# A transformer block with adaptive norm: attention scores from two-part queries and keys, two heads at a time

### Which function is being tuned?

```python
mod = (silu(c) @ wmod).reshape(2, 6, 1, 256)          # sa, ca, ga, sb, cb, gb
ga, gb = (2 * (g >= 0) - 1) * maximum(abs(g), 0.25)   # both gates
h = layernorm(x) * (1 + ca) + sa                      # x: (2, 2048, 256)
q = (h @ wq.T)  # 16 heads of 16;   k, v: 4 groups of 16, one for each 4 heads
att = softmax(where(causal, -inf, q @ k.T / 4))       # causal, 2048 x 2048 per head
x = x + ga * ((att @ v) @ wo.T)
h = layernorm(x) * (1 + cb) + sb
x = x + gb * (relu(h @ W1 + b1) @ W2 + b2)            # 256 -> 1024 -> 256
```

### Which lines change?

Queries and keys are cut into two parts of type float32r instead of three of bf16; three products of parts (48 rows, and two with the maximum) are stacked. Even heads lie on partitions 0 to 49, odd heads on 64 to 113, and keys on both. A step of one head is one matmul with all 128 columns of weights; the planner takes two heads together, one of each side, each with a bank of its own. The "middle" steps (a copy on ScalarE, a subtraction on GpSimd) fall away. In the opening, the gates and the first chunks' projections are ordered anew.

```diff
-Q_PARTS = (0, 0, 0, 1, 1, 2)
-K_PARTS = (0, 1, 2, 0, 1, 0)
+Q_PARTS = (0, 1, 0)
+K_PARTS = (0, 0, 1)
 ROWS = len(Q_PARTS) * HD
 SHIFT_ROWS = ROWS + 2
+SIDES = 2
+SIDE = P // SIDES
+PAIRS = GH // SIDES
-RING = 3
+RING = 4
...
     if step[0] == "scores":
-        return columns(step[1], step[3])
+        return columns(step[1], step[3]) / SIDES
...
+def form_of(step):
+
+    if step[0] in ("scores", "max"):
+        return "sides"
+    return "narrow" if step[0] == "values" or step[0] == "fill" and step[1] in ("wo", "down") else "full"
...
-        change = CHANGE if step[0] in PE_STEPS and self.full != is_full(step) else 0
+        change = CHANGE if step[0] in PE_STEPS and self.form != form_of(step) else 0
...
+    def on_side(self, side, width, ready):
+
+        if side == 0:
+            self.begun = max(self.pe, ready + WEIGHTS)
+        self.pe = self.begun + 16 + 0.415 * width
+        return self.pe + PE_LATENCY
...
         fitted.append(queues[q].pop()[1])
         model.take(fitted[-1])
+        if fitted[-1][0] in ("scores", "max"):
+            fitted.append(queues[q].pop()[1])
+            assert side_of(fitted[-1]) == 1
+            model.take(fitted[-1])
...
-        return [("max", c, g, m, i, k) for m in range(GH) for i in range(CT) for k in range(local(c) + 1)]
+        return [("max", c, g, SIDES * pair + side, i, k) for pair in range(PAIRS) for i in range(CT)
+                for k in range(local(c) + 1) for side in range(SIDES)]
...
-    intro += fill("xT", 0, DH) + fill("kv", 0, 1) + fill("q", 0, 1) + stats("ln1", 1)
-    intro += [("middle", "kv", 0, 0), ("middle", "q", 0, 0)] + fill("q", 0, DH)[1:] + fill("v", 0, 1)
-    intro += [("middle", "q", 0, 1)] + stats("xn1", 1) + fill("xT", 1, DH)
-    intro += fill("mod", 0, 2)[1:] + fill("gate", 0, B) + [("gates",), ("split", "up")]
-
-    begin = fill("kv", 1, 1) + maxima(0, 0) + [("negmax", 0, 0), ("maxrows", 0, 0)] + fill("q", 1, 1)
-    begin += [("middle", "kv", 1, 0), ("middle", "q", 1, 0)] + fill("q", 1, DH)[1:] + fill("v", 1, 1)
-    begin += [("middle", "q", 1, 1)]
+    intro += fill("xT", 0, DH) + stats("ln1", 1) + fill("kv", 0, 1) + fill("q", 0, 1)
+    intro += fill("q", 0, DH)[1:] + fill("v", 0, 1)
+    intro += stats("xn1", 1) + fill("mod", 0, 2)[1:] + fill("gate", 0, B) + fill("xT", 1, DH) + [("gates",)]
+    intro += fill("kv", 1, 1)
+
+    begin = maxima(0, 0) + [("negmax", 0, 0), ("maxrows", 0, 0)]
+    begin += fill("q", 1, 1) + [("split", "up")] + fill("q", 1, DH)[1:] + fill("v", 1, 1)
...
-                    narrow(psum[:, bank_of[step], first:], k_stack[0:SHIFT_ROWS, g, slices(key_tile(c, j))],
-                           q_stack[0:SHIFT_ROWS, c % 2, GH * g + h, first:]).then_inc(s_scores, 1)
+                    rows = slice(side_of(step) * SIDE, side_of(step) * SIDE + SHIFT_ROWS)
+                    nc.tensor.matmul(psum[:, bank_of[step], first:], k_stack[rows, g, slices(key_tile(c, j))],
+                                     q_stack[rows, c % 2, PAIRS * g + h // SIDES, first:],
+                                     start=True, stop=True).then_inc(s_scores, 1)
...
-                    narrow(psum[:, bank_of[step], 0:wide], q_stack[0:ROWS, c % 2, GH * g + m, slices(i)],
-                           k_stack[0:ROWS, g, keys:keys + wide]).then_inc(s_max_ready, 1)
+                    rows = slice(side_of(step) * SIDE, side_of(step) * SIDE + ROWS)
+                    nc.tensor.matmul(psum[:, bank_of[step], 0:wide],
+                                     q_stack[rows, c % 2, PAIRS * g + m // SIDES, slices(i)],
+                                     k_stack[rows, g, keys:keys + wide],
+                                     start=True, stop=True).then_inc(s_max_ready, 1)
...
-                    nc.vector.tensor_tensor(rest[:, n, :], psum[:, bank, :], part[0][:, n, :],
+                    nc.vector.tensor_tensor(part[1][:, n, :], psum[:, bank, :], part[0][:, n, :].bitcast(F32),
                                             ALU.subtract).then_inc(done, 1)
```

More of the change, by code:

```diff
@@ L77 @@
 PIECES = {"wo": 2, "down": MT}
-GATE_STEPS = 5
+GATE_STEPS = 4
 PROBS = 3
+SCRATCH = 2
 SCALES = 6
@@ L128, in te_time, with side_of @@
     return 0
-def is_full(step):
-    return step[0] == "fill" and step[1] not in ("wo", "down")
+def form_of(step):
+    if step[0] in ("scores", "max"):
+        return "sides"
+    return "narrow" if step[0] == "values" or step[0] == "fill" and step[1] in ("wo", "down") else "full"
+def side_of(step):
+    return (step[4] if step[0] == "scores" else step[3]) % SIDES
 def max_width(step):
@@ L148, in __init__ @@
         self.done = {}
-        self.exps, self.frees = [], []
-        self.full = True
+        self.exps, self.frees, self.rows = [], [], 0
+        self.form = "full"
         self.drained = [0.0] * FILLS_ALONE
@@ L157, in get, with two_free @@
         return self.done.get(key, float("inf"))
+    def two_free(self):
+        return sorted(self.free.values())[1]
     def ready(self, step):
@@ L163, in ready @@
             u = self.number[(c, g, j)]
-            when = [min(self.free.values())] + (self.exps[-RING:][:1] if len(self.exps) >= RING else [])
+            when = [self.two_free()] + (self.exps[1 - RING:][:1] if len(self.exps) >= RING else [])
             if u >= PROBS:
@@ L181, in ready @@
             _, c, g, m, i, k = step
-            when = [min(self.free.values())] + (self.frees[-RING:][:1] if len(self.frees) >= RING else [])
+            when = [self.two_free()] + (self.frees[1 - RING:][:1] if len(self.frees) >= RING else [])
             if (m, i, k) == (0, 0, 0):
@@ L249, in take @@
         kind = step[0]
-        if kind in PE_STEPS and self.full != is_full(step):
+        if kind in PE_STEPS and self.form != form_of(step):
             self.pe += CHANGE
-            self.full = not self.full
+            self.form = form_of(step)
         ready = self.ready(step) if kind not in ("load", "load_raw", "load_mod", "load_back", "split", "ones", "gates", "scale") else 0
@@ L272, in take @@
             busy = width if step[5] < local(step[1]) else width + 80
-            self.frees.append(self.on_dve(busy, self.on_pe(0.423 * width, ready)))
+            self.frees.append(self.on_dve(busy, self.on_side(side_of(step), width, ready)))
             self.hold(step, self.frees[-1])
@@ L279, in take @@
             self.hold(step, self.frees[-1])
-            self.done[("row", *step[1:])] = self.frees[-1] + ROW_DMA
+            self.done[("row", *step[1:])] = self.frees[-1] + (ROW_DMA if self.rows else ROW_DMA_FIRST)
+            self.rows += 1
         elif kind in ("ln1", "ln2"):
@@ L290, in take @@
                     self.on_pool(2360, done)
[L291 to L294, removed]
         elif kind == "split":
@@ L364, in maxima @@
     def maxima(c, g):
-        return [("max", c, g, m, i, k) for m in range(GH) for i in range(CT) for k in range(local(c) + 1)]
+        return [("max", c, g, SIDES * pair + side, i, k) for pair in range(PAIRS) for i in range(CT)
+                for k in range(local(c) + 1) for side in range(SIDES)]
     def project(c):
-        steps = fill("kv", c, 1) + fill("q", c, 1) + [("middle", "kv", c, 0)]
-        return steps + fill("q", c, DH)[1:] + [("middle", "q", c, 0)] + fill("v", c, 1) + [("middle", "q", c, 1)]
+        return fill("kv", c, 1) + fill("q", c, DH) + fill("v", c, 1)
     def stats(kind, c):
@@ L436, in make_plan @@
         for s in window:
-            while steps and (asked + (max_width(steps[0]) + 64) / 2) / load <= spent / room:
-                asked += max_width(steps[0]) + 64
-                middle.append(steps.pop(0))
+            while steps and (asked + (max_width(steps[0]) + 64) * SIDES / 2) / load <= spent / room:
+                asked += SIDES * (max_width(steps[0]) + 64)
+                middle += steps[:SIDES]
+                del steps[:SIDES]
             middle.append(s)
@@ L539, in adaln_block @@
     negs = tally(steps("negmax"), 3)
-    negrows = tally(steps("maxrows"), DMA)
+    negrows = tally(steps("maxrows"), SIDES * DMA)
     lns = tally(lambda s: last_tile(s, "ln1", "ln2"), 3)
@@ L545, in adaln_block @@
     projections = tally(splits)
-    stacks = [tally(lambda s, n=n: splits(s) and column(s) == n, DMA * len(Q_PARTS)) for n in range(DH + 1)]
+    stacks = [tally(lambda s, n=n: splits(s) and column(s) == n, SIDES * DMA * len(Q_PARTS)) for n in range(DH + 1)]
     vTs = tally(lambda s: ends(s) and s[1] == "kv")
@@ L751, in _ @@
                     sp.wait_ge(s_row, 1)
-                    for r in range(ROWS, SHIFT_ROWS):
-                        sp.dma_start(k_stack[r:r + 1, :, :].rearrange("a g (t n) -> a (g t) n", n=P), ones[:])\
+                    for r in (side * SIDE + row for side in range(SIDES) for row in range(ROWS, SHIFT_ROWS)):
+                        sp.dma_start(k_stack[r:r + 1].bitcast(F32).rearrange("a g (t n) -> a (g t) n", n=P), ones[:])\
                             .then_inc(s_ones, DMA)
@@ L757, in _ @@
```

(31 more changed lines are left out.)

68 lines of the change are left out of this document (28 added, 40 removed).

### What did one profiled run look like?

The page is one execution under the profiler, slowest core; times in us unless marked ns, Lnnn a source line. Parts: engine busy times, 40 slices in busy tenths (PEclk is TensorE's granted clock), DMA queues, the critical chain, the costliest instruction groups (busy, mean ns, idle before and its releaser), DMA issues.

```text
span 1157.4 us, 38321 instructions
## 1 busy us (share of the span) xinstructions
PE 1090.2 (94%) x16320; PEld 587.0 (51%) x16320; DVE 841.9 (73%) x2251; ACT 766.3 (66%) x1583; POOL 194.2 (17%) x351
## 2 busy tenths in 40 slices
PE   5688999999999999999989989999999999999978
PEld 4443455545555444544555655574555554454445
DVE  3689877888779888873476867798877988887020
ACT  5255776388774778777676377638877467877941
POOL 4333131102110102101141142110211001110020
PEclk9789999999999999999999999999999999999999
DMA  9610040002100002200114105000410000000000
GB/s 267 88 15 3 2 70 2 12 29 46 27 3 11 29 3 45 27 2 3 36 29 47 64 27 69 3 21 2 55 18 2 11 12 3 2 3 2 3 19 20
DMA packets 32379, 32.79 MB, mean 28 GB/s; under 512 B 4560, under 2 KB 31440, under 8 KB 32208
## 3 DMA queue, kind: packets, MB, share of 16 engines
q1 hardware_dynamic: 31664, 29.81, 13.5%
q10 hardware_dynamic: 544, 0.53, 0.1%
HBM read 10.10 MB, written 4.19 MB: 12 GB/s over the span
## 4 chain that ended last, share of the span: by engine, by line
PE 78%; ACT 11%; DVE 3%; issue 1%; POOL 1%; DMA 0%; DVEq 0%; POOLq 0%; ACTq 0%
PE psum L1082 46%; PE psum L1121 18%; ACT probs L900 7%; PE psum L1088 4%; PE psum L1089 3%; PE psum L1090 3%; ACT xn L908 1%; PE psum L1188 1%; DVE row_max L968 1%; ACT hT L937 1%; PE psum L1170 1%; ACT h_part L940 1%; ACT o_sb L915 1%; DVE scratch L973 1%; PE psum L1192 0%
## 5 line engine op out<-in xcount | busy, mean ns | idle before, releaser
L900 ACT ACTIVATE probs<-psum 128x512 f32<-128x512 f32 (+3 forms) x1280 | 597.7, 541 | 254.9 <-PE psum L1082 251.8
L968 DVE TENSOR_REDUCE row_max<-psum 128x1 f32<-128x512 f32 x768 | 500.5, 684 | 71.7 <-PE psum L1082 68.6
L1082 PE MATMUL psum<-k_stack,q_stack 96*32 96x512 bf16 (+3 forms) x5120 | 403.9, 352 | 10.4 <-DVE rest L1045 6.5
L1082 PE MATMUL psum<-q_stack,k_stack 98*32 98x512 bf16 (+3 forms) x5120 | 390.3, 350 | 7.7 <-DVE row_max L973 2.8
L1121 PE MATMUL psum<-probs,values 128*32 128x512 f32 (+3 forms) x2560 | 294.7, 531 | 13.9 <-POOL probs L870 5.5
L973 DVE CUSTOM_DVE_ANT_0 scratch<-psum,causal 128x128 bf16<-128x128 f32 (+3 forms) x512 | 242.3, 483 | 59.4 <-issue 45.1
L1082 PEld LDWEIGHTS psum<-k_stack,q_stack 96*32 96x32 bf16 x5120 | 146.4, 97 | 196.1 <-issue 55.8
L870 POOL TENSOR_SCALAR_AFFINE_SELECT probs<-probs 128x256 f32<-128x256 f32 x256 | 103.4, 408 | 760.7 <-ACT probs L900 759.1
L1082 PEld LDWEIGHTS psum<-q_stack,k_stack 98*32 98x32 bf16 x5120 | 145.9, 96 | 159.2 <-issue 33.4
L1082 PE MATMUL psum<-wdown_g,relu 128*32 128x256 f32 x2048 | 131.2, 379 | 0.0
L1121 PEld LDWEIGHTS psum<-probs,values 128*32 128x32 f32 x2560 | 76.8, 110 | 65.0 <-ACT o_sb L915 13.6
(11 more groups left out here) (89 smaller groups left out, 613.4 us busy)
## 6 DMA issues: line engine op xcount, KB each, us to landing
q_stack<-part SPq DMA_DIRECT2D x96, 128.0 KB, 4.6
xs<-x SPq DMA_DIRECT2D x8, 512.0 KB, 4.2
out<-xs SPq DMA_DIRECT2D x16, 256.0 KB, 2.2
k_stack<-part SPq DMA_DIRECT2D x48, 64.0 KB, 2.7
wdown_g<-w_down SPq DMA_DIRECT2D x2, 1024.0 KB, 10.2
relu<-w_mod SPq DMA_DIRECT2D x1, 1024.0 KB, 7.8
probs<-w_up SPq DMA_DIRECT2D x1, 1024.0 KB, 10.5
relu<-w_mod ACTq DMA_DIRECT2D x1, 512.0 KB, 5.6
```

What stands on the lines that cost most here:

```text
L900: nc.scalar.activation(probs[:, u % PROBS, h, first:], psum[:, bank_of[step], first:], ACT.Exp, scale=SCALE).then_inc(s_exp, 1)
L968: nc.vector.tensor_reduce(to, psum[:, bank, :], AX_X, ALU.max).then_inc(s_max_free, 1)
L1082: last = nc.tensor.matmul(to[slices(t, VW)], w[:, slices(t, VW)], moving, start=start, stop=stop, skip_group_check=True)
```

### How fast was the old version?

| | |
|---|---|
| time, median of 3 | 1158.61 us (1155.3 to 1160.54) |
| profiled execution: its own time, its span | 1159.13 us, 1157.4 us |
| busy: PE, PEld, DVE, ACT, POOL | 1090.2, 587.0, 841.9, 766.3, 194.2 us |
| matmuls and weight loads | 16320 each |
| score matmuls at L1082, with the queries as the result's rows / with the keys there | 5120 / 5120, busy 403.9 / 390.3 us |
| values matmuls at L1121 | 2560, busy 294.7 us |
| row maxima: L968 / L973 | 768, 500.5 us / 512, 242.3 us |
| exponentials: L900 | 1280, 597.7 us |
| chain that ended last | PE 78%, ACT 11%, DVE 3% |

### What was predicted before the run?

TensorE was taken to set the pace in the long middle, with VectorE the next limit. 1159 - 140 (middle) + 20 (mutual waits) - 15 (last rounds, opening) = 1024 us, 8 times in 10 between 975 and 1090.

### What happened to the run time?

The edit cost 4.2% of the run time.

The kernel after takes 1206.14 us (median of 4, 1202.88 to 1215.03) against 1159.44 us before: ratio 1.0415, 95% interval 1.0375 to 1.0455. It is slower by 4%, where 1024 us was forecast. Its profiled execution took 1204.46 us and has a span of 1202.7 us.

The account below looks back on a forecast made before the run.

Parts of the forecast that it names:

- VectorE as the next limit: Long middle: VectorE, keeping its maxima, limits next at 95% busy; about 120 us less of 800, 140 over the whole middle.
- the last rounds and the opening: Last rounds, without maxima and held by ScalarE sooner, and the shorter opening: together perhaps 15 us less.
- What bounds the kernel: Long middle, 200 to 1000 us: TensorE sets the pace, busy 191 to 198 of every 200 us.
- What falls away: Score and maxima products on TensorE: two heads on different partitions stream at once, saving about 235 us.
- The way to the slow side that was named: Float32r pairs: halves do not overlap or weight loads do not hide, two 0.24 us steps, about 1215 us; slower 0.08.
- What a change of form costs: TensorE between scores and values: two changes in each of 320 units, 640 at 0.11 us, 70 us back.
- The clock: TensorE's granted clock: the prediction gave no term or size for it.
- Two near limits waiting on each other: TensorE and VectorE in the middle, near-equal loads in a fixed order: waits cost some 20 us.

### Why was the prediction wrong?

The direction was wrong: 1024 us was forecast, 1206.14 us measured, against 1159.44 before. The forecast said that two heads at once would save 235 us of TensorE's time and changes of form give 70 back; that VectorE as the next limit would leave 140 us of it; that two near-equal limits would cost 20 us, and the last rounds and the opening give 15.

**What bounds the kernel: right.** TensorE sets the pace in both kernels: from 200 to 1000 us it is busy 188 to 196 of every 200 us after the change.

**What falls away: right.** The forecast was that two heads on different partitions stream at once, for 235 us. They do: a pair of 512-column heads takes 0.233 us, where one head took 0.218. All the pairs together have the columns of 1088 such pairs, which makes 253.5 us against 483.0 before, or 229 us less. The way to the slow side that was named, a pair that takes two full steps with about 1215 us in all, did not occur; that the measured time lies near its figure is chance.

**What a change of form costs: the first step that failed.** It was priced at 0.11 us, each way, from one place where narrow matmuls on 98 rows gave way to full ones; 70 us in all. The count was right (633 turns between pairs and narrow matmuls), the price was not, for these turns are others: matmuls on 50 rows next to narrow ones on 128. Between heads on 98 rows and values the kernel before paid nothing, so its trace had no price for it. Values ahead of a pair take 0.996 us instead of 0.860, the pair ahead of values 0.329, and the pair behind them 0.335, against 0.233 between its own. One turn to the values and back costs 0.33 us, not 0.22, and wo, down and the full matmuls pay as well. The sum is 151 us: 103.4 in scores and maxima (356.9 us against the bare 253.5), 34.2 in the values, 9.3 in wo and down, 4.1 in the full ones. Two runs show what it is made of. The kernel before with its stacks cut to 50 rows, and nothing else of the change, went from 1160.66 to 1283.48 us, with values at 0.995 us and 110 us more TensorE work without waits, while a head among heads kept 0.218 us: half-height matmuls next to full-height ones are what costs. The kernel after with bf16 instead of float32r stacks took 1144.09 us, 62 us less: its weight loads took 94 ns instead of 195, and the pair behind values 0.226 us instead of 0.335. That took 57 us off the work without waits: 14 in the pairs themselves (1088 times 0.013 us) and 43 in loads that had lain open. So of the 151 us some 43 are exposed 32-bit loads (an estimate from the two traces). The other 108 are what the bf16 kernel still pays, with distances at the turns that agree with the 50-row run's within 0.005 us: the rows.

**The clock: not in the sum at all.** The mean granted clock fell from 0.982 to 0.933; the time at the lower of its two levels (1.2 GHz) rose from 41 us in 6 falls to 160 us in 19, each of 3 to 17 us, which costs 55 us more. The forecast took every duration from stretches at the full clock. That waits alone do it is not borne out: the kernel before with 50 rows also falls to 0.934, with fewer waits than before, though 102 of its 171 us at the lower level are one stretch in the opening, and one fall comes right behind 12 us in which TensorE was never idle. With readers given half of the columns, pairs have 0.950, and the kernel before treated so 0.977, but pairs still wait more there (123 us against 63).

**Two near limits waiting on each other: right in kind, mis-sized.** 20 us were set aside; waits rose by 68 us, from 96 to 164. VectorE was to be the next limit at 95% busy, but is 65 to 83% busy in the middle. TensorE is faster where it streams and then stands for the reader of a bank: a single wait of scores and maxima for ScalarE is 0.48 us (106.8 over 222) where it was 0.30 (63.0 over 212), and for VectorE 0.47 (102.1 over 216) where it was 0.32 (60.3 over 188). With readers given half of the columns in both kernels, both take the same time (1131.57 and 1130.17 us), so all but 1.4 of the 47 us between them goes with the readers' load. It is not the pairing of the plan that makes these waits: planned one head at a time, the same kernel takes 1290.87 us, and its score and maxima loads wait nearly as long for ScalarE and VectorE together (202 us, 209 with pairs).

**The main cause**: of the 229 us that two heads at once save on TensorE, 151 go back at once to the changes between half-height and full-height matmuls and their exposed 32-bit loads. The 78 us that are left are less than the 55 of low clock and the 68 of waits that came with the change: -78 + 55 + 68 = +45 us, the measured difference of the spans. The forecast's own sum fails in these three terms: 70 for 151, none for 55, 20 for 68.

What stays open: why 60 us more of waits are left in the kernel after even when its readers are half idle, and what makes the clock fall, and how its loss divides between half-height matmuls and standing still. The planner reckons every change at 100 ns and no low clock, so its order rests on prices that are not the measured ones; a plan made with the measured surcharges, each where it falls, was not tried. Raising that one constant to 500 made it 1352.68 us, by more waits and a lower clock.

### What carries over to other kernels?

Before packing small matmuls onto half of the rows, count how often they alternate with full-height work: here each turn out and back cost 0.33 us, while a pair of heads saves 0.20 (twice 0.218 less 0.233), and the low clock and the waits come on top. In 16 bits the weight loads of the half-height matmuls hid, and the kernel was 62 us faster for it, if the precision allows that. Longer runs of half-height work, or neighbours of the same height, would mean fewer turns, but neither is shown to pay here: the one plan with fewer turns took 1352.68 us, with more waits and a lower clock. Take the price of a change of form from the forms that will meet, not from another pair of forms, and count a busy TensorE at the lower clock as a cost of its own.

### What did the runs show that was not expected?

- Four narrow bf16 matmuls for a head cost the same 0.218 us on 50 rows as on 98, but next to values on 128 rows they made these 0.135 us longer and were themselves 0.10 us longer ahead of them. The two constants cost 120 us.
- The granted clock stayed at its lower level for 102 us in the 50-row kernel, whose TensorE was 95% busy in that stretch (97.50 of 103 us), and it stayed at 1.00 from 400 to 600 us with the same kind of work.
- The same 2560 products of heads took 1206, 1291 and 1353 us by the order alone (planned in pairs, one at a time, and in pairs with fewer changes); the time at the lower clock rose with it, 160, 256 and 375 us.
